# Hybrid convolution, attention and scan kernel: the attention's scores in float32 on two halves of the array's rows, its turned probabilities copied once, low parts on GpSimd, heads chained

## The chip, the cores and the metric

The kernel runs on 1 core of one Trainium2 chip. The metric is device time in microseconds, the median of several executions. All times of a trace are of one profiled execution, from its first to its last instruction (its span). The engines are TensorE (PE, with PEld for its weight loads), VectorE (DVE), ScalarE (ACT), GpSimd (POOL) and SyncE (SP), which here issues most DMAs.

## The reference, cut to what matters

Input is an image `x` of (2, 256, 64, 64) in float32. The change touches only the first of three layers; mamba, MLP and mixture of experts behind it stay as they are.

```python
gx = x.reshape(b * g, cq, h, w)                 # 8 heads of 64 channels, 4096 pixels
query, key_, value = (_gconv3x3(gx, w) for w in (qw, kw, vw))
gated = gx * sigmoid(g_h) * sigmoid(g_w)        # gates from the query's row and column means
qn = (gated - mean) * rsqrt(var + EPS) * gnw + gnb
scores = einsum('bgnc,bgmc->bgnm', qf, kf) / 16 # qf from qn, kf from key_: 4096 x 4096 a head
attn = softmax(scores, axis=-1)
ctx = einsum('bgnm,bgmc->bgnc', attn, vf)
```

## The kernel before, in words

Phases run one after another: `conv_phase`, `attention_phase`, `tokens_phase`, mamba, MLP, routing, experts, gather. Each engine has its own hand-written program in each phase, and semaphores tie them.

`conv_phase` loops over 4 pairs of heads (128 channels). PE makes k in 8 chunks of 512 columns, 9 taps each (L230), then v in the same way (L256), in float32. A float32 matmul shows as two records in the trace. `ps_k` has two buffers. k is split into three bfloat16 parts of falling size: ACT copies the high part (L291) and the middle one (L293), DVE makes the remainders (L395, L400). q (`gated`) is normalized by ACT (L316) and split in the same way, by ACT (L319), DVE (L429) and POOL (L163, L165); in the last pair ACT and DVE do POOL's part (L322, L433). Parts go to HBM as `q_split` and `k_split`, v as high and low halves in `v_split`.

`attention_phase` takes 8 heads of 32 tiles; a tile is 128 queries against 4096 keys. `load` brings ten half-height bfloat16 pieces of q and k and one of v for a head, for two heads ahead. The work of a tile in steps k = 0 to 7 (TG = 8 groups of 512 keys):

- PE `scores`: 8 chunks of 512 columns, each of three bfloat16 matmuls over all 128 rows (L534): the 64 channels stand twice in the rows, with different parts.
- DVE `copies` (L615): a chunk from `ps_s` (4 buffers) to `prob`, scaled, with its maximum; `maximum` (L620).
- ACT `exps` (L586): the exponential of 1024 columns, in place, with its sum.
- PE `transposes` (L543): four 128 x 128 blocks of `prob` into `ps_t` (2 buffers).
- ACT `his` (L592): bfloat16 high part; DVE `los` (L624): `ps_t` minus it.
- PE `values` (L554): 4 high and 4 low parts as weights, v moving, into `ps_o`; two steps behind the transposes.
- DVE `finish` (L628 to L635): division by the sum, into `o_head`.

Scores, copies and the first exponential belong to the tile after the one whose transposes run. The lists `SCORES_AT`, `EXPS_AT`, `MAX_AT` and `FINISH_AT` say in which step each piece stands. A head begins with all scores of its first tile and ends with an emptied pipeline.

Of the kernel before, what the change touches and what calls it, by code (L numbers as in the profile page):

```python
# [8 lines left out]
ALU = mybir.AluOpType  # L9
# [63 lines left out]
def conv_phase(nc, ctx, ident, x, qw, kw, vw, c1w, c1b, gnw, gnb, q_split, k_split, v_split):  # L73
# [49 lines left out]
    k_summed, k1_ready, kres_ready, k2_ready, k3_ready = (sem(n) for n in ("k_summed", "k1_ready", "kres_ready", "k2_ready", "k3_ready"))  # L123
    v_summed, v1_ready, v2_ready = sem("v_summed"), sem("v1_ready"), sem("v2_ready")
    q_ready, q1_ready, qres_ready, q2_ready, q3_ready = (sem(n) for n in ("q_ready", "q1_ready", "qres_ready", "q2_ready", "q3_ready"))
# [15 lines left out]
    with nc.Block() as block:  # L141
        @block.gpsimd
        def _(pool):
# [14 lines left out]
            def step(i, b, last_pair):  # L158

                if not last_pair:  # L160
                    pool.wait_ge(qres_ready, ONE + i + 1)
                    pool.wait_ge(q_stored, ONE + i * 48)
                    pool.tensor_copy(qp[1][:, :], resid[:, :]).then_inc(q2_ready, 1)  # L163
                    pool.wait_ge(q2_ready, ONE + i + 1)
                    pool.tensor_tensor(qp[2][:, :], resid[:, :], qp[1][:, :], ALU.subtract).then_inc(q3_ready, 1)  # L165
            pairs(pool, step)

        @block.sync
        def _(sp):
# [18 lines left out]
            def step(i, b, last):  # L188
                if not last:
                    sp.wait_ge(xn_ready, ONE + i + 1)  # L190
                    stand(sp, stood)
                    load(i + 1)
                sp.wait_ge(k3_ready, ONE + (i + 1) * NCH)
                sp.wait_ge(k2_ready, ONE + (i + 1) * NCH)
                stand(sp, stood)
                for n in range(3):
                    sp.dma_start(k_split[n, ds(i * P, P), :], kp[n][:, :]).then_inc(k_stored, 16)
# [4 lines left out]
                sp.wait_ge(q3_ready, ONE + i + 1)  # L202
                stand(sp, stood)
                for n in range(3):
# [3 lines left out]
            sp.wait_ge(k_stored, ONE + 48 * PAIRS)  # L208
            sp.wait_ge(v_stored, ONE + 16 * PAIRS)
            sp.wait_ge(q_stored, ONE + 48 * PAIRS)  # L210

        @block.tensor
        def _(pe):
# [6 lines left out]
            def step(i, b, last_pair):  # L220
                xpad = xpads[b]
                pe.wait_ge(xn_ready, ONE + i + 1)
                for c in range(NCH):
                    if c < 2:
                        pe.wait_ge(vc_ready, ONE + i * NCH)
                    else:
                        pe.wait_ge(kres_ready, ONE + i * NCH + c - 1)
# [15 lines left out]
                for c in range(NCH + 1):  # L243
# [5 lines left out]
                    if c < NCH:  # L249
                        if c < 2:  # L250
                            pe.wait_ge(kres_ready, ONE + i * NCH + NCH - 1 + c)
# [21 lines left out]
        def _(act):  # L273
# [12 lines left out]
            def step(i, b, last_pair):  # L286
                act.wait_ge(k_stored, ONE + i * 48)
# [29 lines left out]
                act.wait_ge(q_ready, ONE + i + 1)  # L317
                act.wait_ge(q_stored, ONE + i * 48)
                act.activation(qp[0][:, :], gated[:, :], ACT.Copy).then_inc(q1_ready, 1)  # L319
                if last_pair:  # L320
                    act.wait_ge(qres_ready, ONE + i + 1)
                    act.activation(qp[1][:, :], resid[:, :], ACT.Copy).then_inc(q2_ready, 1)  # L322
# [6 lines left out]
        def _(dve):  # L329
# [57 lines left out]
            def step(i, b, last_pair):  # L387
                link = Links(i + 1)
                dve.wait_ge(k_stored, ONE + i * 48)
                for c in range(NCH + 1):  # L390
                    if c < NCH:
                        dve.wait_ge(k1_ready, ONE + i * NCH + c + 1)
                        if c > 1:
                            dve.wait_ge(k3_ready, ONE + i * NCH + c - 1)
                        dve.tensor_tensor(kres[:, c % 2, :], ps_k[:, c % 2, :], kp[0][:, c * CH:(c + 1) * CH],  # L395
                                          ALU.subtract).then_inc(kres_ready, 1)
                    if c:
                        dve.wait_ge(k2_ready, ONE + i * NCH + c)
# [6 lines left out]
                for g in range(TILE_GROUPS):  # L405
# [21 lines left out]
                dve.wait_ge(q1_ready, ONE + i + 1)  # L427
                dve.wait_ge(q3_ready, ONE + i)
                dve.tensor_tensor(resid[:, :], gated[:, :], qp[0][:, :], ALU.subtract).then_inc(qres_ready, 1)  # L429
                if last_pair:  # L430
                    dve.wait_ge(q2_ready, ONE + i + 1)
                    dve.wait_ge(q_stored, ONE + i * 48)
                    dve.tensor_tensor(qp[2][:, :], resid[:, :], qp[1][:, :], ALU.subtract).then_inc(q3_ready, 1)  # L433
# [10 lines left out]
def attention_phase(nc, ctx, ident, q_split, k_split, v_split, attn_out):  # L444


# [7 lines left out]
    qa, qb, ka, kb, kc = ([sb(f"{n}{j}", [P, L], BF16) for j in range(2)] for n in ("q12_", "q13_", "k11_", "k22_", "k31_"))  # L454
    vv = [sb(f"v12_{j}", [P, QT, P], BF16) for j in range(2)]
    prob = [sb(f"prob{j}", [P, L]) for j in range(2)]
    hi, lo = sb("p_hi", [P, 2, CH], BF16), sb("p_lo", [P, 2, CH], BF16)
    mx, nmx = sb("mx", [P, 2, NCH]), sb("nmx", [P, 2])
# [3 lines left out]
    ps_s = ctx.enter_context(nc.psum_tensor("ps_s", [P, 4, CH], F32))  # L462
# [4 lines left out]
    s_ready, s_copied, max_ready, exp_ready = sem("s_ready"), sem("s_copied"), sem("max_ready"), sem("exp_ready")  # L467
    t_ready, hi_ready, lo_ready, pv_done = sem("t_ready"), sem("hi_ready"), sem("lo_ready"), sem("pv_done")
    o_ready, o_stored, fin_step = sem("o_ready"), sem("o_stored"), sem("fin_step")

    LOADS = 11
    SC = L // CH
    EC = SC // 2
    TG = L // CH
    scale = 1.0 / 16.0


    SCORES_AT = (0, 0, 1, 2, 3, 4, 5, 6)

    EXPS_AT = (0, 2, 4, 6)  # L480
    MAX_AT = 6
    FINISH_AT = 2

    def tiles(eng, head, step):

        step(head * QT, 0, 0, False, True)
        with eng.Fori(0, QT // 2 - 1) as it:
            for u in (1, 0):
                step(head * QT + it * 2 + 2 - u, it * 2 + 2 - u, u, True, True)
        step(head * QT + QT - 1, QT - 1, 1, True, False)  # L490

    def heads(eng, body):
        with eng.Fori(0, HEADS // 2) as hp:
            for j in range(2):
                body(hp * 2 + j, j, hp)

    start_semaphores()
    with nc.Block() as block:
        @block.sync
        def _(sp):  # L500
            def load(h, j):
                rows = ds(h * DH, DH)
                top, bottom = slice(0, DH), slice(DH, P)
                for dst, part, src in ((qa[j][top], 0, q_split), (qa[j][bottom], 1, q_split),
                                       (ka[j][top], 0, k_split), (ka[j][bottom], 0, k_split),
                                       (kb[j][top], 1, k_split), (kb[j][bottom], 1, k_split),
                                       (qb[j][top], 0, q_split), (qb[j][bottom], 2, q_split),
                                       (kc[j][top], 2, k_split), (kc[j][bottom], 0, k_split)):
                    sp.dma_start(dst, src[part, rows, :]).then_inc(loaded[j], 16)
                sp.dma_start(vv[j][:, :, :].rearrange("p t c -> p (t c)"), v_split[h]).then_inc(loaded[j], 16)  # L510

            def store(h, j):
                sp.wait_ge(o_ready, ONE + (h + 1) * QT + 1)
# [14 lines left out]
        def _(pe):  # L528
            def head(h, j, hp):
                def scores(g, t, u, c):  # L530

                    pe.wait_ge(s_copied, ONE + g * SC + c + 1)
                    for n, (a, b) in enumerate(((qa, ka), (qa, kb), (qb, kc))):
                        last = pe.matmul(ps_s[:, c % 4, :], a[j][:, ds(t * P, P)], b[j][:, c * CH:(c + 1) * CH],  # L534
# [1712 lines left out]
```

## Time and profile before

| what | us |
|---|---|
| median of 3 runs | 9130.96 (9113.76 to 9133.64) |
| profiled execution | 9120.24 |
| its span | 9118.2 |

The convolutions take the first 600 us, the attention runs from 658 to about 3840 us, the rest follows. PE is busy for 89% of the span, DVE for 76%, ACT for 56%, POOL for 42% (almost nothing of it in the attention). The busy time of PE includes what overlaps in its pipeline, so start-to-start distances tell more of its pace than durations. Rows of the timeline give start, duration, engine, line, operation and count; those of PE run longer than their pace.

### The profile page before, as it was taken

The page shows a single profiled execution, that of the slowest core. Times are in us where ns is not written, and L with a number is a line of the kernel's source. Part 1 is how long each engine was busy: PE and PEld are TensorE (multiplying, and loading weights), DVE is VectorE, ACT ScalarE, POOL GpSimd, SP SyncE. Part 2 cuts the span into 40 slices and gives each one's busy share as a digit, 9 for nine tenths or more (in the row PEclk, how much of TensorE's full clock was granted, in tenths as well). Part 3 has the DMA queues.
Part 4 walks back from the last instruction along what each step waited for, and adds up shares of the span by engine and source line. Part 5 has one row for each costly group of instructions (what it writes and reads, how often), then busy time and mean ns, then how long its engine had stood idle before and what let it go on. Part 6 is the DMA issues. An engine that isn't in the chain of part 4 may idle for free. (4 is left out here: it accounts for less than half of the span.)

```text
span 9118.2 us, 145832 instructions
## 1 busy us (share of the span) xinstructions
PE 8092.2 (89%) x44996; PEld 4779.7 (52%) x44996; DVE 6910.1 (76%) x11667; ACT 5070.7 (56%) x8536; POOL 3849.0 (42%) x1769
## 2 busy tenths in 40 slices
PE   8969999999999999858999999999999998684993
PEld 3436666666666666633444444444444443353883
DVE  3428888888888888748998899899999999561116
ACT  2227777777777777635666666666556665221223
POOL 1000000000000000019999999999999999332005
PEclk9989999999999999969999999999999999897996
DMA  1130101011010100041111111111111111233213
GB/s 66 60 115 0 33 0 33 0 33 32 0 33 0 33 0 5 30 164 63 66 65 65 65 65 65 60 65 65 61 63 58 63 65 60 102 130 117 74 54 118
DMA packets 177488, 512.23 MB, mean 56 GB/s; under 512 B 32790, under 2 KB 71348, under 8 KB 148912
## 3 DMA queue, kind: packets, MB, share of 16 engines
q1 hardware_dynamic: 162096, 467.73, 15.5%
q10 hardware_dynamic: 8960, 25.17, 0.7%
q0 software_dynamic: 6144, 16.33, 0.5%
q14 instruction: 209, 1.71, 0.1%
q8 instruction: 79, 1.29, 0.1%
HBM read 377.49 MB, written 132.12 MB: 56 GB/s over the span
## 5 line engine op out<-in xcount | busy, mean ns | idle before, releaser
L1426 DVE TENSOR_TENSOR_SCAN hh<-mb_ps_da,state,hh 128x512 f32<-128x512 f32 x2048 | 2491.2, 1266 | 127.6 <-POOL hh L1339 73.1
L1339 POOL TENSOR_TENSOR hh<-dtx,bb 128x1024 f32<-128x1024 f32 x1024 | 2399.3, 2368 | 226.4 <-PE mb_ps_y L1088 221.8
L1229 ACT ACTIVATE mb_ps_da<-dt,amat 128x512 f32<-128x512 f32 x2048 | 1393.1, 686 | 1346.2 <-DVE hh L1426 1337.6
L1088 PE MATMUL mb_ps_y<-hh,ident 128*128 128x512 f32 x4096 | 1983.8, 612 | 18.3 <-POOL hh L1345 12.7
L534 PE MATMUL ps_s<-k,q 128*128 128x512 bf16 x6144 | 1618.3, 381 | 79.3 <-DMA v<-v_split 69.3
L624 DVE TENSOR_TENSOR p_lo<-ps_t,p_hi 128x512 bf16<-128x512 f32 x2048 | 1408.9, 688 | 330.4 <-ACT p_hi L592 329.7
L592 ACT ACTIVATE p_hi<-ps_t 128x512 bf16<-128x512 f32 x2048 | 1212.3, 592 | 754.1 <-PE ps_t L543 751.1
L1316 POOL MEMSET keep<- 128x17 f32 x1 | 0.1, 114 | 3502.6 <-POOLq L54 3502.6
L615 DVE TENSOR_SCALAR_CACHE_REDUCE prob<-ps_s 128x512 f32<-128x512 f32 x2048 | 1376.2, 682 | 61.5 <-PE ps_s L534 46.4
L543 PE MATMUL ps_t<-ident,prob 128*128 128x128 f32 x8192 | 1299.0, 281 | 9.4 <-ACT prob L586 9.4
L1088 PEld LDWEIGHTS mb_ps_y<-hh,ident 128*128 128x128 f32 x4096 | 792.9, 196 | 967.9 <-issue 858.3
L586 ACT ACTIVATE prob<-prob,nmx 128x1024 f32<-128x1024 f32 x1024 | 1170.5, 1143 | 135.8 <-DVE nmx L620 106.8
L1433 DVE TENSOR_TENSOR hh<-hh,mb_ps_c 128x1024 f32<-128x1024 f32 x768 | 923.5, 1202 | 263.2 <-PE mb_ps_c L1077 232.0
L554 PE MATMUL ps_o<-v,p_hi 128*128 128x128 bf16 x8192 | 979.5, 221 | 55.6 <-DVE p_lo L624 29.1
L554 PEld LDWEIGHTS ps_o<-v,p_hi 128*128 128x128 bf16 x8192 | 727.8, 98 | 484.3 <-DVE p_lo L624 335.1
L554 PE MATMUL ps_o<-v,p_lo 128*128 128x64 bf16 x8192 | 916.9, 193 | 0.0
L543 PEld LDWEIGHTS ps_t<-ident,prob 128*128 128x128 f32 x8192 | 863.0, 141 | 16.5 <-ACT prob L586 11.7
L534 PEld LDWEIGHTS ps_s<-k,q 128*128 (+1 forms) x6144 | 593.4, 98 | 430.1 <-issue 90.3
L554 PEld LDWEIGHTS ps_o<-v,p_lo 128*128 128x128 bf16 x8192 | 722.2, 98 | 144.9
L1345 POOL TENSOR_TENSOR hh<-hh,cc 128x1024 f32<-128x1024 f32 x256 | 606.4, 2369 | 8.7 <-ACT state L1238 8.7
L1077 PE MATMUL mb_ps_c<-xbc,pick 128*128 128x512 bf16 x768 | 302.4, 394 | 266.3 <-DVE hh L1433 265.1
L1038 PE MATMUL mb_ps_p<-mb_u,win 128*128 128x512 f32 x1024 | 503.7, 617 | 15.4 <-DMA win<-in_L_attn_in_proj_w 15.4
(229 smaller groups left out, 8272.9 us busy)
## 6 DMA issues: line engine op xcount, KB each, us to landing
bb<-mb_bc SPq DMA_DIRECT2D x128, 1024.0 KB, 4.6
cc<-mb_bc SPq DMA_DIRECT2D x256, 256.0 KB, 3.1
k<-k_split SPq DMA_DIRECT2D x48, 512.0 KB, 15.2
q<-q_split SPq DMA_DIRECT2D x32, 512.0 KB, 16.6
mb_u<-u SPq DMA_DIRECT2D x32, 512.0 KB, 3.2
m_dirs<-mo SPq DMA_DIRECT2D x32, 512.0 KB, 8.3
ex_w<-in_L_ffn_w SPq DMA_DIRECT2D x16, 1024.0 KB
k_split<-k_part SPq DMA_DIRECT2D x12, 1024.0 KB
```

The costliest lines, as they stand in the source:

```text
L534: last = pe.matmul(ps_s[:, c % 4, :], a[j][:, ds(t * P, P)], b[j][:, c * CH:(c + 1) * CH], start=(n == 0), stop=(n == 2))
L543: last = pe.transpose(ps_t[:, k % 2, m * P:(m + 1) * P], prob[u][:, (4 * k + m) * P:(4 * k + m + 1) * P], ident[:, :])
L554: last = pe.matmul(ps_o[:, u, 0:cols], part[:, k % 2, m * P:(m + 1) * P], vv[j][:, 4 * k + m, 0:cols], start=(k == 0 and m == 0 and n == 0 ...
L586: act.activation(prob[u][:, cs], prob[u][:, cs], ACT.Exp, bias=nmx[:, u:u + 1], accum_out=rs[:, u, c:c + 1]).then_inc(exp_ready, 1)
L592: act.activation(hi[:, k % 2, :], ps_t[:, k % 2, :], ACT.Copy).then_inc(hi_ready, 1)
L615: dve.tensor_scalar(prob[u][:, c * CH:(c + 1) * CH], ps_s[:, c % 4, :], scale, -FLT_MAX, ALU.mult, ALU.max, accum_out=mx[:, u, c:c + 1]).t ...
L624: dve.tensor_tensor(lo[:, k % 2, :], ps_t[:, k % 2, :], hi[:, k % 2, :], ALU.subtract).then_inc(lo_ready, 1)
L1088: last = pe.matmul(ps_y[:, kk, :], ident[:, :], hh[:, r % RING, kk, :], start=(r % S == 0), stop=(r % S == S - 1))
L1229: act.activation(ps_da[:, exp_bank(e), :], dt[:, j, blk, :], ACT.Exp, scale=amat[:, j, blk, r % S:r % S + 1]).then_inc(da_ready, 1)
L1339: pool.tensor_tensor(hh[:, r % RING], dtx[:, j, half(r // S)], bb[:, r % S, :].unsqueeze(1).broadcast_to([P, HK, CH]), ALU.mult).then_inc( ...
L1426: dve.tensor_tensor_scan(h, a, h, state[:, s.j, q % S, blk:blk + 1], ALU.mult, ALU.add).then_inc(scanned, 1)
L1433: dve.tensor_tensor(hh[:, r % RING], hh[:, r % RING], ps_c[:, :].unsqueeze(1).broadcast_to([P, HK, CH]), ALU.mult).then_inc(hc_dve, 1)
```

## The change

In `conv_phase`, k is copied once in float32 (`kimg`), q is stored as `gated` in float32, and all splitting of both is gone. The v path is as before.

In `attention_phase`:

- A head's k lies in `kf`: even chunks of 512 keys in rows 0 to 63, odd ones in rows 64 to 127. q stands in both halves. A score chunk is one float32 matmul over 64 rows, and two of them, on the two halves, make a pair with one semaphore. The program gives them tiles of 64 x 128 of the array.
- `ps_s` is two buffers of two banks; DVE copies 1024 columns at a time, 4 times a tile.
- Turned probabilities are copied once, in float32, to a ring of four (`pt`), by ACT in steps 0, 1, 3, 4, 6 and by DVE in 2, 5, 7. The high part is the upper half of each float32 word, read in place with a step of two (`hi_view`). POOL subtracts it for the low part.
- `values` runs three steps behind; the scores stand in steps 0 and 3, two pairs each.
- POOL copies 128 columns of q for the tile after next into `qcur`.
- The loop over heads has no empty pipeline at a head's end: the last tile of a head makes the scores of the next head's first.

```diff
@@ conv_phase, ACT
-                    act.activation(kp[0][:, cs], ps_k[:, c % 2, :], ACT.Copy).then_inc(k1_ready, 1)
-                    act.wait_ge(kres_ready, ONE + i * NCH + c + 1)
-                    act.activation(kp[1][:, cs], kres[:, c % 2, :], ACT.Copy).then_inc(k2_ready, 1)
+                    act.activation(kimg[:, cs], ps_k[:, c % 2, :], ACT.Copy).then_inc(k_ready, 1)
...
@@ conv_phase, SP
-                for n in range(3):
-                    sp.dma_start(q_split[n, ds(i * P, P), :], qp[n][:, :]).then_inc(q_stored, 16)
+                sp.dma_start(q_full[ds(i * P, P), :], gated[:, :]).then_inc(q_stored, 16)
...
@@ attention_phase
+    ON_ACT, ON_DVE = (0, 1, 3, 4, 6), (2, 5, 7)
+    PAIRS_AT, COPY_AT, TOTAL_AT, MAX_AT, FINISH_AT = (0, 0, 3, 3), (0, 1, 3, 4), 2, 4, 5
+    EXPS_AT = (6, 0, 2, 4)
+    Q_AT = 4
+    hi_view = pt[:, :, :].bitcast(BF16)
...
@@ SP
+                for half in range(2):
+                    part = slice(DH * half, DH * half + DH)
+                    sp.dma_start(kf[j][part], k_full[rows, :].rearrange("d (c two n) -> d two c n", two=2, n=CH)[:, half]).then_inc(loaded[j], 16)
+                    sp.dma_start(qf[j][part], q_full[rows, :]).then_inc(loaded[j], 16)
...
@@ PE
+            def scores(g, u, j, p):
+                pe.wait_ge(s_copied, ONE + g * PAIR + p + 1)
+                for half in range(2):
+                    rows = slice(DH * half, DH * half + DH)
+                    last = pe.matmul(ps_s[:, p % 2, half, :], qcur[u][rows, :], kf[j][rows, p, :], start=True, stop=True)
+                last.then_inc(s_ready, 1)
...
+                    his = hi_view[:, k % RING, 2 * m * P + 1:2 * (m + 1) * P:2]
+                    los = lo[:, k % RING, m * P:(m + 1) * P]
+                    pe.matmul(ps_o[:, u, 0:P], his, vv[j][:, 4 * k + m, :], start=(k == 0 and m == 0), stop=False)
...
@@ ACT
+            def turn(s, k):
+                act.wait_ge(t_ready, ONE + s.g * TG + k + 1)
+                act.wait_ge(pv_done, ONE + s.g * TG + k + 1)
+                act.activation(pt[:, k % RING, :], ps_t[:, k % 2, :], ACT.Copy).then_inc(pt_act, 1)
+            def step(s):
                 for k in range(TG):
+                    if k in ON_ACT:
+                        turn(s, k)
+                    for c in range(1, PAIR):
+                        if EXPS_AT[c] == k:
+                            exps(s.g, s.u, c)
+                    if EXPS_AT[0] == k and s.after:
+                        exps(s.g + 1, 1 - s.u, 0)
...
@@ POOL
+                pool.tensor_tensor(lo[:, k % RING, :], pt[:, k % RING, :], hi_view[:, k % RING, 1::2], ALU.subtract).then_inc(lo_ready, 1)
...
@@ DVE
+                dve.tensor_scalar(prob[u][:, 2 * p * CH:2 * (p + 1) * CH], ps_s[:, p % 2, :, :].rearrange("p a n -> p (a n)"), scale, -FLT_MAX,
+                                  ALU.mult, ALU.max, accum_out=mx[:, u, p:p + 1]).then_inc(s_copied, 1)
```

Two places in the programs' order. First PE, inside the loop over a head's tiles, around step 0 of a tile and the start of step 1; `ps_t` is the target of transposes, `ps_s` of scores, `ps_o` of values. Before:

```order
L543 MATMUL ps_t<-ident,prob1 128x128 [waits lo_ready,exp_ready]
L543 MATMUL ps_t<-ident,prob1 128x128 x3
L532 REGISTER_ALU
L534 MATMUL ps_s<-k11_0,q12_0 128x512 [waits s_copied]
L534 MATMUL ps_s<-k22_0,q12_0 128x512
L534 MATMUL ps_s<-k31_0,q13_0 128x512
L549 REGISTER_ALU
L554 MATMUL ps_o<-v12_0,p_hi 128x128 [waits lo_ready]
```

After, from the end of step 0's values on:

```order
L552 REGISTER_ALU
L516 ISA [waits q_ready]
L519 MATMUL ps_s<-k_head0,q_tile0 128x512 [waits s_copied]
L519 MATMUL ps_s<-k_head0,q_tile0 128x512
L516 REGISTER_ALU
L519 MATMUL ps_s<-k_head0,q_tile0 128x512 [waits s_copied]
L519 MATMUL ps_s<-k_head0,q_tile0 128x512
L483 REGISTER_ALU [waits exp_ready]
L527 MATMUL ps_t<-ident,prob1 128x128 [waits pt_dve]
L527 MATMUL ps_t<-ident,prob1 128x128 x3
```

Three bfloat16 matmuls in each step have become four float32 ones at once, in two of eight steps; the other six have transposes and values alone. Second ACT. Before, steps 3 to 6 of a tile (`p_hi` is the high part):

```order
L592 ACTIVATE p_hi<-ps_t 128x512 [waits pv_done,t_ready]
L590 REGISTER_ALU
L592 ACTIVATE p_hi<-ps_t 128x512 [waits pv_done,t_ready]
L586 ACTIVATE prob,rs<-prob,nmx 128x1024
L590 REGISTER_ALU
L592 ACTIVATE p_hi<-ps_t 128x512 [waits pv_done,t_ready]
L590 REGISTER_ALU
L592 ACTIVATE p_hi<-ps_t 128x512 [waits pv_done,t_ready]
L584 REGISTER_ALU
L586 ACTIVATE prob,rs<-prob,nmx 128x1024 [waits max_ready]
```

After (`p_turned` is the float32 copy), one tile from step 0 to step 6:

```order
L580 ACTIVATE p_turned<-ps_t 128x512 [waits pv_done,t_ready]
L574 ACTIVATE prob,rs<-prob,nmx 128x1024
L580 ACTIVATE p_turned<-ps_t 128x512 [waits pv_done,t_ready]
L574 ACTIVATE prob,rs<-prob,nmx 128x1024
L580 ACTIVATE p_turned<-ps_t 128x512 [waits pv_done,t_ready] x2
L574 ACTIVATE prob,rs<-prob,nmx 128x1024
L580 ACTIVATE p_turned<-ps_t 128x512 [waits pv_done,t_ready]
L574 ACTIVATE prob,rs<-prob,nmx 128x1024 [waits max_ready]
```

Three of the eight copies have left ACT; the exponentials keep their places behind the copies of steps 0, 1, 4 and 6.

## Rows read from the trace of the kernel before

**Rows 1.** Busy time by stage: columns as named in the row's head.
```profile
core 0: us, PE busy (x) PEld busy (x) DVE busy (x) ACT busy (x) POOL busy (x), PEclk, DMA share, GB/s
800.00:1000.00 200.00, 198.45 (x1970) 139.51 (x1970) 176.31 (x474) 148.88 (x263) 0.00 (x0) 1.00 0.00 0
```

**Rows 2.** Timeline of PE in the attention: start us, us, operation, count.
```profile
1000.89 0.63 PE L543 MATMUL ps_t<-ident,prob 128*128 128x128 f32 x4
1001.36 0.81 PE L534 MATMUL ps_s<-k,q 128*128 128x512 bf16 x3
1002.01 0.22 PE L554 MATMUL ps_o<-v,p_hi 128*128 128x128 bf16 x1
...
1002.35 0.63 PE L543 MATMUL ps_t<-ident,prob 128*128 128x128 f32 x4
```

**Rows 3.** Waits in the attention, 600 to 3900 us: total, times, longest.
```profile
PEld ps_o L554 <- DVE p_lo L624: 335.1, 792, 1.2
```

**Rows 4.** Timeline at the first tile of the first and second head.
```profile
666.82 1.15 ACT L586 ACTIVATE prob<-prob,nmx 128x1024 f32<-128x1024 f32 x1 [36.39 <-DVE nmx L620]
...
668.12 0.66 PE L543 MATMUL ps_t<-ident,prob 128*128 128x128 f32 x4 [0.97 <-ACT prob L586]
...
668.81 0.60 ACT L592 ACTIVATE p_hi<-ps_t 128x512 bf16<-128x512 f32 x1 [0.75 <-PE ps_t L543]
...
669.30 1.14 ACT L586 ACTIVATE prob<-prob,nmx 128x1024 f32<-128x1024 f32 x1
...
1063.80 0.66 PE L543 MATMUL ps_t<-ident,prob 128*128 128x128 f32 x4 [0.97 <-ACT prob L586]
```

**Rows 5.** Timeline of PE in the convolutions, float32 matmuls of v and of k.
```profile
130.71 7.89 PE L256 MATMUL ps_k<-xpad,wv 128*128 128x512 f32 x18
138.44 0.60 PE L264 MATMUL ps_v<-ident,v_chunk 128*128 128x128 f32 x4
...
192.25 48.13 PE L230 MATMUL ps_k<-xpad,wk 128*128 128x512 f32 x108 [4.19 <-DVE k_resid L395]
```

**Rows 6.** Timeline in mamba: matmuls on 16 rows between ones on 128.
```profile
4387.00 0.38 PE L1077 MATMUL mb_ps_c<-xbc,pick 128*128 128x512 bf16 x1
...
4387.31 1.98 PE L1038 MATMUL mb_ps_p<-xf,wdt 16*128 16x512 f32 x4
...
4387.84 0.18 PEld L1038 LDWEIGHTS mb_ps_p<-xf,wdt 16*128 16x128 f32 x1 [0.24 <-issue]
...
4389.22 0.30 PEld L1088 LDWEIGHTS mb_ps_y<-hh,ident 128*128 128x128 f32 x2 [0.76 <-DVE hh L1433]
```

**Rows 7.** Timeline of DVE in the attention.
```profile
1003.57 0.68 DVE L615 TENSOR_SCALAR_CACHE_REDUCE prob<-ps_s 128x512 f32<-128x512 f32 x1
...
1004.18 0.69 DVE L624 TENSOR_TENSOR p_lo<-ps_t,p_hi 128x512 bf16<-128x512 f32 x1
```

**Rows 8.** Groups on POOL: busy us, mean ns; idle before.
```profile
L1615 POOL TENSOR_TENSOR ml_m<-ml_m,ml_back 128x1024 f32<-128x1024 f32 x16 | 43.4, 2714 | 16.6 <-DMA ml_m<-m_dirs 16.6
L1352 POOL TENSOR_TENSOR xf<-xf,xbc 64x512 f32<-64x512 f32 x32 | 37.0, 1155 | 72.3 <-ACT xbc L1201 65.9 <-POOL hh L1339 6.2
```

**Rows 9.** Groups on PE and PEld, 0 to 4600 us: weight loads of low parts and transposes.
```profile
L543 PEld LDWEIGHTS ps_t<-ident,prob 128*128 128x128 f32 x8192 | 863.0, 141 | 16.5 <-ACT prob L586 11.7 <-issue 2.8
L554 PEld LDWEIGHTS ps_o<-v,p_hi 128*128 128x128 bf16 x8192 | 727.8, 98 | 484.3 <-DVE p_lo L624 335.1 <-issue 2.1
```

**Rows 10.** Timeline between convolutions and attention.
```profile
599.75 3.62 ACT L319 ACTIVATE q_part<-gated 128x4096 bf16<-128x4096 f32 x1
...
616.02 1.78 SPq L205 DMA_DIRECT2D q_split<-q_part  x3
629.14 1.11 SPq L509 DMA_DIRECT2D q<-q_split  x2
...
658.15 9.00 PE L534 MATMUL ps_s<-k,q 128*128 128x512 bf16 x30 [69.30 <-DMA v<-v_split]
```

More of the change, by code:

```diff
@@ L474, in attention_phase @@
+    t_ready, pt_act, pt_dve, lo_ready, pv_done = sem("t_ready"), sem("pt_act"), sem("pt_dve"), sem("lo_ready"), sem("pv_done")
+    o_ready, o_stored, fin_step, stood = sem("o_ready"), sem("o_stored"), sem("fin_step"), sem("at_stood")
+    LOADS = 5
+    PAIR = 4
     TG = L // CH
+    LAG = 3
     scale = 1.0 / 16.0
[L478 to L490, printed above, removed]
@@ new lines, in tiles, with heads @@
+    def tiles(eng, h, j, hp, step, opening, closing):
+        step(Tile(h, j, hp, 0, 0, opening, closing, first=True))
+        step(Tile(h, j, hp, 1, 1, opening, closing))
+        with eng.Fori(1, QT // 2 - 1) as it:
+            for u in range(2):
+                step(Tile(h, j, hp, it * 2 + u, u, opening, closing))
+        step(Tile(h, j, hp, QT - 2, 0, opening, closing))
+        step(Tile(h, j, hp, QT - 1, 1, opening, closing, last=True))
+    def heads(eng, step):
+        tiles(eng, 0, 0, 0, step, True, False)
+        tiles(eng, 1, 1, 0, step, False, False)
+        with eng.Fori(1, HEADS // 2 - 1) as hp:
+            for j in range(2):
+                tiles(eng, hp * 2 + j, j, hp, step, False, False)
+        tiles(eng, HEADS - 2, 0, HEADS // 2 - 1, step, False, False)
+        tiles(eng, HEADS - 1, 1, HEADS // 2 - 1, step, False, True)
@@ L497, in attention_phase, with turned @@
+    def turned(eng, g, k):
+        if k < 0:
+            g, k = g - 1, k + TG
+        if k in ON_ACT:
+            eng.wait_ge(pt_act, ONE + g * len(ON_ACT) + ON_ACT.index(k) + 1)
+        else:
+            eng.wait_ge(pt_dve, ONE + g * len(ON_DVE) + ON_DVE.index(k) + 1)
     start_semaphores()
@@ L578, in _, with transposes @@
-            heads(pe, head)
+            def scores(g, u, j, p):
[4 more added lines that the diff above has]
+                last.then_inc(s_ready, 1)
+            def transposes(s, k):
+                pe.wait_ge(exp_ready, ONE + s.g * PAIR + k // 2 + 1)
+                turned(pe, s.g, k - 2)
+                for m in range(4):
+                    last = pe.transpose(ps_t[:, k % 2, m * P:(m + 1) * P],
+                                        prob[s.u][:, (4 * k + m) * P:(4 * k + m + 1) * P], ident[:, :])
+                last.then_inc(t_ready, 1)
@@ new lines, in step @@
+            def step(s):
+                for k in range(TG):
+                    transposes(s, k)
+                    if k >= LAG:
+                        values(s.g, s.u, s.j, k - LAG)
+                    elif s.before:
+                        values(s.g - 1, 1 - s.u, s.jb, TG - LAG + k)
+                    if s.after:
+                        if k == 0:
+                            pe.wait_ge(q_ready, ONE + s.g + 2)
+                            if s.next_head:
+                                pe.wait_ge(loaded[s.ja], ONE + (s.hpa + 1) * 16 * LOADS)
+                        for p in range(PAIR):
+                            if PAIRS_AT[p] == k:
+                                scores(s.g + 1, 1 - s.u, s.ja, p)
+                if not s.after:
+                    for k in range(LAG):
+                        values(s.g, s.u, s.j, TG - LAG + k)
@@ L580, in _ @@
+            pe.wait_ge(loaded[0], ONE + 16 * LOADS)
+            pe.wait_ge(q_ready, ONE + 1)
+            for p in range(PAIR):
+                scores(0, 0, 0, p)
+            heads(pe, step)
         @block.scalar
@@ new lines, in step @@
+            def step(s):
+                for k in range(TG):
+                    if k == TOTAL_AT and s.before:
+                        total(s.g - 1, 1 - s.u)
+                    if s.after:
+                        for p in range(PAIR):
+                            if COPY_AT[p] == k:
+                                copies(s.g + 1, 1 - s.u, p)
+                        if k == MAX_AT:
+                            maximum(s.g + 1, 1 - s.u)
+                    if k in ON_DVE:
+                        turn(s, k)
+                    if k == FINISH_AT and s.before:
+                        if s.oh_again:
+                            dve.wait_ge(o_stored, ONE + (s.h - 1) * 16)
+                        finish(s.g - 1, s.tb, 1 - s.u, s.jb)
+                if not s.after:
+                    total(s.g, s.u)
+                    finish(s.g, s.t, s.u, s.j)
@@ L667, in tokens_phase @@
+            for t, v in ((s_copied, 2), (pv_done, 4), (o_ready, 2)):
+                dve.sem_inc(t, v)
+            for p in range(PAIR):
+                copies(0, 0, p)
+            maximum(0, 0)
+            heads(dve, step)
 def tokens_phase(nc, ctx, ident, x, attn_out, t1, u1):
```

273 lines of the change are left out of this document (95 added, 178 removed).

## The prediction

> **What bounds the kernel now.** The page's slices and the busy time by stage come first. In the attention PE is busy for 198.5 of 200 us at a granted clock of 1.00, DVE for 176, ACT for 149, POOL for none [rows 1]. The stretch holds 1970 matmuls, a tile has 24 + 32 + 64 = 120, so a tile takes 200 x 120 / 1970 = 12.18 us. Next the timeline of PE. Four transposes take 0.47 us from start to start (1000.89 to 1001.36), three score matmuls 0.65 and eight value matmuls 0.34 [rows 2]. A step is 1.46 us, a tile 11.68, and 0.5 us a tile is waiting. The table of waits names it: PE for DVE's low part, 335 us in the attention, 1.3 us a tile in PEld's terms, part of it under running matmuls [rows 3]. So PE's work is the bound, with DVE close behind. A head, from its first transposes to the next head's, takes 1063.80 - 668.12 = 395.7 us [rows 4], that is 12.36 a tile; 32 x 12.18 = 389.8, so the emptied pipeline costs 5.9 us a head. Eight heads are 3165 us of the span of 9118.2. Whatever the attention gains or loses comes from the time of a tile, times 256.
>
> **Scores.** Out go 24 bfloat16 matmuls, 5.2 us a tile. In come 8 float32 matmuls, two passes each. A float32 pass of 512 columns takes 0.429 us: 18 of them from 130.71 to 138.44 [rows 5]. One after the other, 16 passes are 6.87 us, more than what goes out. The halves pay only if both run at once, and no row of before shows two matmuls on different rows. I take it that PE starts them in program order: first pass and second pass of the lower half, then both of the upper half. The lower half's second pass must wait for its first, the upper half's first pass can then run beside it, and its second pass beside the next pair's first. A burst of two pairs then takes 5 slots of 0.429, 2.15 us, instead of 8 (3.43) or 4 (1.72).
>
> **Change of the array's tiles.** A burst stands between matmuls over 128 rows. The trace has a like case in mamba, 16-row matmuls between 128-row ones. The bfloat16 matmul before them starts at 4387.00 and should hand over after 0.22 us (the pace in [rows 2]); the next starts at 4387.31, 0.09 late. Four passes should end at 4387.31 + 4 x 0.429 = 4389.03; the next starts at 4389.22, 0.19 late [rows 6]. The first pass there takes 0.53 us (the third load of weights comes at 4387.84), 0.10 more than 0.43: its weights are not loaded ahead. So a change costs 0.09 of emptying and 0.10 of exposed load, 0.19, and a burst has two, 0.39. It becomes 2.54 us. The bound below is one change free (2.34), above 0.2 more a burst, for a second exposed load of 0.105 us [rows 9] at each change.
>
> The Trainium skill, TensorEngine Tiling, Key Properties, says that changing the tiling mode drains the TensorE; it speaks against this change, and the trace agrees with its 0.19 us. By the figures of the Trainium skill, TensorE: Matmul & The Clock Gate (a drain of 128 cycles, a load of P / 1.2 ns), a change is 0.05 + 0.11 = 0.16 us, an estimate that would give 30 us less in all than the row.
>
> **Transposes and values.** Eight times 0.47 and 0.34 us stay, 6.48 us a tile. The weights of the high part are now read with a step of two. A bfloat16 load takes 98 ns but is paced at about 43 (eight in 0.34 us), a float32 one 141 ns, 105 ns of busy time each (863 us over 8192) [rows 2, 9]. If the step costs nothing, values stay at 0.34; if the four high loads go at 0.105, a group grows by up to 4 x (0.105 - 0.043) = 0.25 us. I take nothing, since type and count are those of the bfloat16 row.
>
> **DVE, ACT and POOL.** DVE paces a 512-column copy from PSUM at 0.61 us (1003.57 to 1004.18) [rows 7]. Four of 1024 are at most 4.9 us, three turned copies 1.8, sums, division and maximum some 1.2 as before: 7.9 us a tile instead of 176 / 200 x 12.18 = 10.7. ACT keeps four exponentials (1.14) and drops from eight copies to five (0.49), 7.0 us [rows 4]. POOL gets eight subtractions of 512 columns. The nearest row is 1.155 us for 512 float32 columns; with another engine beside it a 1024-column one took 2.71, so at most 1.36 [rows 8]. That is 9.2 to 10.9 us, and a small copy of q. None of them is above the time of a tile below.
>
> **The chain that decides.** In a tile, scores now stand in steps 0 and 3 alone, so between the transposes of steps 4, 6 and the next tile's 0 there are only 2 x 0.81 = 1.62 us of PE work each. On ACT, the exponential that step 6 needs stands behind the copy of step 4, and the next tile's first one behind the copy of step 6. The start of a head shows this chain with nothing in its way: transposes at 668.12, copy at 668.81 (0.69), next exponential at 669.30 (0.49), and exponential to transposes from 666.82 to 668.12 (1.30) [rows 4]. That is 2.48 us twice, 4.96, where PE has 3.24 us of work. Before, the scores of steps 5 and 6 filled it. So a tile takes the work up to step 4's transposes, 4 x 0.81 + 2 bursts, and the chain: 3.24 + 5.08 + 4.96 = 13.28 us; 1.7 us of it is PE waiting for ACT. POOL keeps up: its low part of step 4 is ready about 1.9 us after that copy starts, and values need it 3 us after.
>
> **Around it.** In three passages between pairs PE waited 4.19 us for the split of k, behind ACT's and DVE's split of q [rows 5]; k is now released by one copy, which stands behind the 3.8 us normalization alone, while PE has 15 us of chunks: -12.6. The last q is ready at 599.75 instead of 616.02: -16.3 [rows 10]. Its store is 2.1 MB, not 3.1, about -1. The first head's load took 658.15 - 629.14 = 29 us for 6.3 MB [rows 10]; 4.2 MB at this rate are 19.4: -9.6. The first tile has longer copies in two buffers, and the end one more step of lag and POOL: +3.5 together. That is -36. The emptied pipelines at seven heads' ends go too (41 us); they are inside the 3165.
>
> **The sum.** 256 x 13.28 = 3400, less 3165, is +235; with -36 the span is 9118.2 + 199 = 9317 us, and 2 us lie around it: 9319. The profiled execution is 10.7 us below the median; I keep **9319**, about +2%. Break-even is at (3165 + 36) / 256 = 12.50 us a tile, bursts of 2.15 us: five slots without any change cost. The case's own range, with bursts of 2.34 to 2.74, is 9217 to 9421.
>
> **Rivals.**
> - **Four slots.** The halves run side by side from their first pass. A burst is 1.72 + 0.39 = 2.11, a tile 12.42, the time 9099 (-0.2%), and with one change free 2 x 0.19 less, 9000. For it: different rows share nothing that the trace shows. Against: program order. The Trainium skill, TensorE: Matmul & The Clock Gate, Part 3, has matmuls on different row groups start some 4 ns apart, but none overtake another; no run here shows it. Chance 0.26.
> - **No overlap: the change doesn't do what it says.** Bursts of 8 slots, 3.43 + 0.39 = 3.82: a tile of 15.84, the time 9974, +9%. For it: no row shows an overlap, and a float32 pass already takes two cycles a column. It decides from a burst over 2.8 us. Chance 0.14.
> - **Dearer weights.** The high part's loads with a step of two add 0.25 us in each of steps 0 to 3 (the others lie in the chain's waits): 14.3 us a tile, the time 9575. POOL at over 1.5 us a subtraction would end near it. Chance 0.12.
>
> **How the numbers follow.** The forecast has 0.48. The range runs from 8990, the four slots at their cheapest, to 9600, the dearer weights, and leaves out the case without overlap. The slower cases hold 0.48 + 0.14 + 0.12, of which 0.03 fall near break-even; of the four slots two thirds or more lie below -0.2%. About 0.2% is what a measurement of this kernel can tell from no change. Faster 0.23, same 0.06, slower 0.71.
>
> **What would show it.** In the timeline of PE after: the start of a pair's third pass beside or behind the second; bursts of 2.5 us; two waits of 0.8 us a tile for ACT's `prob`; the loads of high parts at 98 ns; POOL's subtractions near 1.16 us. The forecast fails if bursts are under 2.1 or over 2.8 us, or if the chain's 2.48 us are shorter in the middle of a head than at its start.

## The result and the profile after

The changed kernel takes 9089.52 us (median of 7 runs, 9085.61 to 9104.2) against 9128.98 us (9113.76 to 9134.25) for the kernel before in the same series. The ratio is 0.9961, with a 95% interval of 0.9951 to 0.9971. It is faster by 0.4%, little, but the interval leaves out 1, where 9319 us, 2% slower, was forecast. The profiled execution has a span of 9087.5 us at a mean granted clock of 0.951.

The page of the kernel after, its head and its first part:

```profile
span 9087.5 us, 139266 instructions
PE 7752.1 (85%) x42791; PEld 4630.8 (51%) x42948; DVE 6045.7 (67%) x8270; ACT 4600.2 (51%) x7731; POOL 5971.0 (66%) x4067
```

Busy time by stage, of the kernel after; it answers to [rows 1], with the same columns. PE is busy for 176 of 200 us and not 198: for about an eighth of the attention PE now stands idle. DVE went from 176 to 124, POOL from 0 to 137.

```profile
800.00:1000.00 200.00, 176.29 (x1810) 127.88 (x1810) 123.82 (x258) 119.27 (x211) 136.53 (x146) 1.00 0.00 0
```

**One tile.** The timeline of PE after, the score and transpose lines alone, through one whole tile (step 0 starts at 1005.84, the next tile's at 1018.09):

```profile
1005.84 0.66 PE L527 MATMUL ps_t<-ident,prob 128*128 128x128 f32 x4 [0.67 <-ACT prob L574]
...
1006.77 1.99 PE L519 MATMUL ps_s<-k_head,q_tile 64*128 64x512 f32 x8
...
1008.69 0.66 PE L527 MATMUL ps_t<-ident,prob 128*128 128x128 f32 x4
...
1009.52 0.63 PE L527 MATMUL ps_t<-ident,prob 128*128 128x128 f32 x4
...
1010.33 0.63 PE L527 MATMUL ps_t<-ident,prob 128*128 128x128 f32 x4
...
1013.15 0.66 PE L527 MATMUL ps_t<-ident,prob 128*128 128x128 f32 x4
...
1015.62 0.66 PE L527 MATMUL ps_t<-ident,prob 128*128 128x128 f32 x4 [0.66 <-ACT prob L574]
...
1018.09 0.66 PE L527 MATMUL ps_t<-ident,prob 128*128 128x128 f32 x4 [0.67 <-ACT prob L574]
```

Read it in three pieces. A burst (the score matmuls of one step) is 8 records, two pairs with two passes for each matmul, and takes 1008.69 - 1006.77 = 1.92 us. That is 4 slots of 0.43, the time of one pass, and 0.20. The weight loads of this burst show where the 0.20 lies:

```profile
1006.77 0.30 PEld L519 LDWEIGHTS ps_s<-k_head,q_tile 64*128 64x128 f32 x4
1007.31 0.19 PEld L519 LDWEIGHTS ps_s<-k_head,q_tile 64*128 64x128 f32 x2 [0.23 <-issue]
1007.74 0.19 PEld L519 LDWEIGHTS ps_s<-k_head,q_tile 64*128 64x128 f32 x2 [0.24 <-issue]
```

The first slot is 0.54 us, so 0.11 of it is a load that nothing hides; the last two slots end at 1007.74 + 0.86 = 1008.60, 0.09 ahead of the transposes. The loads come in twos: the single records of PE's passes start in pairs too, some 0.01 us apart (0.43 in `same_half` below, where both matmuls of a pair use one half).

From step 0's transposes to step 4's it is 1013.15 - 1005.84 = 7.31 us, which is 4 x 0.81 and 4.07 for two bursts: 2.04 each. From step 4's transposes to step 6's and from there to the next tile's are two links of the chain through ACT, with a wait for its `prob` in each, 2.47 + 2.47 us. The tile is 12.25 us here, in a stretch that the program has written out. The same lines further on, where the loop runs, for steps 0, 4, 6 and the next tile's 0:

```profile
1303.00 0.65 PE L527 MATMUL ps_t<-ident,prob 128*128 128x128 f32 x4 [0.74 <-ACT prob L574]
...
1310.30 0.66 PE L527 MATMUL ps_t<-ident,prob 128*128 128x128 f32 x4
...
1312.85 0.65 PE L527 MATMUL ps_t<-ident,prob 128*128 128x128 f32 x4 [0.74 <-ACT prob L574]
...
1315.40 0.65 PE L527 MATMUL ps_t<-ident,prob 128*128 128x128 f32 x4 [0.76 <-ACT prob L574]
```

Here the links are 2.55 us and the tile is 12.40. The mean of all 255 distances, from 621.09 to the start of the last tile at 3788.47, is 12.42 us.

The wait on ACT is the chain that was foreseen. The timeline of ACT after, just ahead of the first tile above, with the copies of steps 4 and 6 and the exponential behind each; then the exponential behind step 4's copy in the loop:

```profile
1001.60 0.60 ACT L580 ACTIVATE p_turned<-ps_t 128x512 f32<-128x512 f32 x1 [2.25 <-PE ps_t L527]
1002.09 1.14 ACT L574 ACTIVATE prob<-prob,nmx 128x1024 f32<-128x1024 f32 x1
...
1004.07 0.60 ACT L580 ACTIVATE p_turned<-ps_t 128x512 f32<-128x512 f32 x1 [0.74 <-PE ps_t L527]
1004.56 1.14 ACT L574 ACTIVATE prob<-prob,nmx 128x1024 f32<-128x1024 f32 x1
```
```profile
1311.49 1.14 ACT L574 ACTIVATE prob<-prob,nmx 128x1024 f32<-128x1024 f32 x1
```

PE's transposes at 1005.84 come 1.28 us after the start of the exponential that they need; in the loop it is 1312.85 - 1311.49 = 1.36.

The table of waits after, 600 to 3900 us (total, times, longest), answers to [rows 3]. The wait for DVE's low part is gone; in its place 512 waits, two a tile, for the exponentials:

```profile
PE ps_t L527 <- ACT prob L574: 383.3, 512, 2.8
```

Groups of the page after (busy us, mean ns, idle before), answering to [rows 8] and [rows 9]. POOL's subtraction takes 1039 ns. The high part's weights, read with a step of two, load in 98 ns, as the packed ones did.

```profile
L611 POOL TENSOR_TENSOR p_lo<-p_turned 128x512 bf16<-128x512 f32 x2048 | 2107.1, 1039 | 1027.7 <-ACT p_turned L580 958.1
L539 PEld LDWEIGHTS ps_o<-v,p_turned 128*128 128x128 bf16 x8192 | 749.2, 98 | 1.1 <-POOL p_lo L611 1.1
```

**Where the 31 us of the span came from.** The attention gave nothing. The first head was 395.7 us [rows 4], and 32 tiles of 12.42 are 397.4. But the first head does not stand for all: from first transposes to first transposes, the seven distances before are 395.7, 400.6, 395.4, 402.0, 395.6, 400.8 and 395.9 us, 398.0 in the mean, and after they are 396.2 to 399.7, 397.5 in the mean. In each of the three long ones DVE's copy waits for the store of an earlier head's output, as here (timeline of DVE before):

```profile
1457.57 0.69 DVE L615 TENSOR_SCALAR_CACHE_REDUCE prob<-ps_s 128x512 f32<-128x512 f32 x1 [4.85 <-DMA attn_out<-o_head]
```

From the first transposes to the first matmul of the tokens it was 3190.2 us (to 3858.32) and is now 3192.8 (to 3813.88). All of the gain lies ahead of the attention: its first transposes start at 621.09 instead of 668.12 [rows 4], 47.0 us earlier. The timeline after, of PE's matmuls of k in the second pair and of its first scores, and of SP's store of the last q and first load of the attention (to be held against [rows 5] and [rows 10]):

```profile
172.42 61.97 PE L214 MATMUL ps_k<-xpad,wk 128*128 128x512 f32 x144
...
579.52 0.33 SPq L189 DMA_DIRECT2D q_full<-gated  x1
...
590.73 0.57 SPq L493 DMA_DIRECT2D k_head<-k_full  x1
...
612.07 4.62 PE L519 MATMUL ps_s<-k_head,q_tile 64*128 64x512 f32 x12 [43.52 <-POOL q_tile L621]
```

The 144 matmuls of k run without a break and end about 6.0 us earlier than before (234.2 against 240.2). The load's issue moves from 629.14 to 590.73, 38.4 us. Three passages between pairs are 20.3 of them (6.0, 6.9 and 7.4: PE's first matmul of q in the last pair starts at 498.35 and not 518.66), the end of the last q 16.2, its store 1.9. The load then takes 612.07 - 590.73 = 21.3 us instead of 29.0, which is 7.7.

Of the 47.0 us, 16 are lost again behind: 2.6 in the attention, and most of the rest in mamba, which the change does not touch. The 768 multiplications of its state, first and last start, before, after and in two of the kernels below (`halves_apart`, then `chain_off`):

```profile
L1433 DVE TENSOR_TENSOR hh<-hh,mb_ps_c x768: 1192/1196/1223, 4078.9 to 7799.5; 128x1024 f32<-128x1024 f32 x192
```
```profile
L1449 DVE TENSOR_TENSOR hh<-hh,mb_ps_c x768: 1191/1196/1223, 4035.5 to 7765.8; 128x1024 f32<-128x1024 f32 x192
```
```profile
L1453 DVE TENSOR_TENSOR hh<-hh,mb_ps_c x768: 1190/1195/1223, 4043.8 to 7760.0; 128x1024 f32<-128x1024 f32 x192
```
```profile
L1449 DVE TENSOR_TENSOR hh<-hh,mb_ps_c x768: 1190/1196/1223, 3606.3 to 7340.7; 128x1024 f32<-128x1024 f32 x192
```

That is 3720.6, 3730.3, 3716.2 and 3734.4 us for the same instructions. The 10 us between before and after lie inside this scatter of single executions, and are no effect that the profiles could show. The medians, 39.5 us apart, lie between the 47 and the 31.

### The profile page after: what moved, and what is told of

Same layout as the page of the kernel before. It is cut to its first block and busy times, and to the rows that moved or that the text cites. A ratio compares the mean times of both kernels' runs of the same rounds, so it can differ in the third digit from the quotient of the medians.

```text
span 9087.5 us, 139266 instructions
## 1 busy us (share of the span) xinstructions
PE 7752.1 (85%) x42791; PEld 4630.8 (51%) x42948; DVE 6045.7 (67%) x8270; ACT 4600.2 (51%) x7731; POOL 5971.0 (66%) x4067
## 5 line engine op out<-in xcount | busy, mean ns | idle before, releaser
L611 POOL TENSOR_TENSOR p_lo<-p_turned 128x512 bf16<-128x512 f32 x2048 | 2107.1, 1039 | 1027.7 <-ACT p_turned L580 958.1
L1104 PE MATMUL mb_ps_y<-hh,ident 128*128 128x512 f32 x4096 | 1974.9, 610 | 19.8 <-POOL hh L1361 12.8
L629 DVE TENSOR_SCALAR_CACHE_REDUCE prob<-ps_s 128x1024 f32<-128x1024 f32 x1024 | 1213.4, 1222 | 959.2 <-PE ps_s L519 959.2
L527 PE MATMUL ps_t<-ident,prob 128*128 128x128 f32 x8192 | 1318.5, 284 | 387.0 <-ACT prob L574 383.3
L580 ACT ACTIVATE p_turned<-ps_t 128x512 f32<-128x512 f32 x1280 | 762.3, 596 | 1285.7 <-PE ps_t L527 1285.7
L519 PE MATMUL ps_s<-k_head,q_tile 64*128 64x512 f32 x4096 | 1022.1, 617 | 44.0 <-POOL q_tile L621 43.5
L539 PE MATMUL ps_o<-v,p_turned 128*128 128x128 bf16 x8192 | 971.3, 220 | 0.8 <-POOL p_lo L611 0.8
L539 PEld LDWEIGHTS ps_o<-v,p_turned 128*128 128x128 bf16 x8192 | 749.2, 98 | 1.1 <-POOL p_lo L611 1.1
L639 DVE COPY p_turned<-ps_t 128x512 f32<-128x512 f32 x768 | 531.2, 692 | 239.9 <-PE ps_t L527 234.6
L1054 PE MATMUL mb_ps_p<-xpre,cwd 128*128 128x512 f32 x1024 | 504.6, 617 | 44.7 <-DVE cwd L1478 18.5
L519 PEld LDWEIGHTS ps_s<-k_head,q_tile 64*128 64x128 f32 x4096 | 353.6, 186 | 328.1 <-issue 242.2
```

Of the source, the lines that this page charges most:

```text
L519: last = pe.matmul(ps_s[:, p % 2, half, :], qcur[u][rows, :], kf[j][rows, p, :], start=True, stop=True)
L527: last = pe.transpose(ps_t[:, k % 2, m * P:(m + 1) * P], prob[s.u][:, (4 * k + m) * P:(4 * k + m + 1) * P], ident[:, :])
L539: pe.matmul(ps_o[:, u, 0:P], his, vv[j][:, 4 * k + m, :], start=(k == 0 and m == 0), stop=False)
L611: pool.tensor_tensor(lo[:, k % RING, :], pt[:, k % RING, :], hi_view[:, k % RING, 1::2], ALU.subtract).then_inc(lo_ready, 1)
L629: dve.tensor_scalar(prob[u][:, 2 * p * CH:2 * (p + 1) * CH], ps_s[:, p % 2, :, :].rearrange("p a n -> p (a n)"), scale, -FLT_MAX, ALU.mult ...
L1054: last = pe.matmul(out, lhsT, rhs, start=start, stop=stop)
```

## The experiments

The trace after already said that a burst is four slots. What remained was whether that is overlap of the halves, what decides it, what a change of the array's tiles costs, and whether the chain on ACT is really what holds the attention at its old time. `same_half`, `full_rows`, `halves_apart` and `four_bursts` were executed once each, `full_rows` and `four_bursts` on another chip than the others (the kernel before took 9126.12 us there, once), so their times are held beside the mean tile of their traces: the distance of the first transposes of neighbouring tiles, over 255 of them.

**Both halves on the same rows.** `same_half` takes the scores of both chunks from rows 0 to 63, `full_rows` takes them over all 128 rows, so that each score also holds the other chunk's product; all else is the same work.

```diff
@@ PE scores, same_half
-                    rows = slice(DH * half, DH * half + DH)
+                    rows = slice(0, DH)
@@ PE scores, full_rows
-                    rows = slice(DH * half, DH * half + DH)
+                    rows = slice(0, P)
```

> Of the changed kernel: both score matmuls of a pair take the lower 64 rows, so the odd key chunks' scores are computed from the even ones (this part of the computation is changed). Bursts of two pairs hold 4 float32 matmuls of two passes as before, but all on the same rows. Theory 'the two halves run at once': bursts grow from 4 to 8 slots of 0.43 us, a tile from 12.42 to 15.86 us, the time from 9090 to about 9970 us. Rival 'a pass over 64 rows is simply cheaper, whatever half it is on': bursts stay at 1.9 us and the time at 9090 us.

It took 9978.59 us, 889 more than after; the kernel before, on that chip, 9116.83. Its timeline of PE in the loop, and the same stretch of `full_rows`:

```profile
1302.46 0.63 PE L527 MATMUL ps_t<-ident,prob 128*128 128x128 f32 x4
...
1303.37 3.70 PE L519 MATMUL ps_s<-k_head,q_tile 64*128 64x512 f32 x8
...
1307.00 0.66 PE L527 MATMUL ps_t<-ident,prob 128*128 128x128 f32 x4
...
1307.83 0.64 PE L527 MATMUL ps_t<-ident,prob 128*128 128x128 f32 x4
```
```profile
1304.27 0.63 PE L527 MATMUL ps_t<-ident,prob 128*128 128x128 f32 x4
...
1305.08 3.68 PE L519 MATMUL ps_s<-k_head,q_tile 128*128 128x512 f32 x8
...
1308.59 0.60 PE L527 MATMUL ps_t<-ident,prob 128*128 128x128 f32 x4
1309.37 0.63 PE L527 MATMUL ps_t<-ident,prob 128*128 128x128 f32 x4
```

A burst on one half is 3.63 us, eight slots and 0.20. So a 64-row pass is not cheaper in itself; the 1.7 us a burst that the changed kernel has less come from two halves at once. 889 / 512 = 1.74 us a burst says the same from the runs.

> Of the changed kernel: both score matmuls of a pair run over all 128 rows (each adds the scores of an even and an odd key chunk; this part of the computation is changed). The bursts have 8 slots on shared rows, as with both on the lower half (9979 us there), but the array's tiles never change. Theory 'a burst pays for two changes of the array's tiles, 0.31 us by the rows of the changed kernel': a tile 0.62 us shorter than there, the time about 9820 us; with the 0.39 us of the forecast about 9780 us. Rival 'changes cost nothing': 9979 us.

`full_rows` took 9830.97 us. Its bursts have no change of tiles. From the transposes ahead of a burst to the second ones behind it, it needs 1309.37 - 1304.27 = 5.10 us, `same_half` 1307.83 - 1302.46 = 5.37. The two changes of a burst, in and out, cost 0.27 us together by the rows, and (9978.6 - 9831.0) / 512 = 0.29 by the runs. The mean tile is 15.86 us in `same_half` and 15.31 in `full_rows`, 0.28 for each of two bursts.

**Program order of the halves.** `halves_apart` issues both lower matmuls of a burst and then both upper ones, once both buffers are free. If PE started passes in program order, the upper half could join only at the fourth slot, and a burst would take seven slots or more.

```diff
@@ PE scores
-                pe.wait_ge(s_copied, ONE + g * PAIR + p + 1)
+                if p % 2:
+                    return
+                pe.wait_ge(s_copied, ONE + g * PAIR + p + 2)
                 for half in range(2):
                     rows = slice(DH * half, DH * half + DH)
-                    last = pe.matmul(ps_s[:, p % 2, half, :], qcur[u][rows, :], kf[j][rows, p, :], start=True, stop=True)
-                last.then_inc(s_ready, 1)
+                    for pp in (p, p + 1):
+                        last = pe.matmul(ps_s[:, pp % 2, half, :], qcur[u][rows, :], kf[j][rows, pp, :], start=True, stop=True)
+                        if half:
+                            last.then_inc(s_ready, 1)
```

> Of the changed kernel, the program order inside a burst: lower half of pair 0, lower half of pair 1, upper half of pair 0, upper half of pair 1. Theory 'each half takes its passes whenever its rows are free, whatever stands ahead in program order': bursts stay at 4 slots (1.92 us to the next transposes), the time within 0.3% of 9090 us. Rival 'PE starts passes in program order and only the passes of two neighbouring matmuls on different halves are taken in turn': bursts of 6 or 7 slots, 2.8 to 3.2 us, a tile 1.7 to 2.6 us longer, the time 9520 to 9760 us.

It took 9089.27 us, the time of the kernel after. Its timeline, PE's burst and its weight loads:

```profile
1003.18 1.99 PE L522 MATMUL ps_s<-k_head,q_tile 64*128 64x512 f32 x8
...
1005.10 0.66 PE L531 MATMUL ps_t<-ident,prob 128*128 128x128 f32 x4
```
```profile
1003.17 0.31 PEld L522 LDWEIGHTS ps_s<-k_head,q_tile 64*128 64x128 f32 x4
...
1003.71 0.20 PEld L522 LDWEIGHTS ps_s<-k_head,q_tile 64*128 64x128 f32 x2 [0.23 <-issue]
...
1004.14 0.20 PEld L522 LDWEIGHTS ps_s<-k_head,q_tile 64*128 64x128 f32 x2 [0.23 <-issue]
```

The burst is again 1.92 us, and 1.93 in the mean of all 510 bursts. Loads come in twos, from the second slot on 0.43 apart, though in the program four passes of the lower half now stand ahead of the first upper one. So each half takes its next pass when its own rows are free, and the other half's passes ahead of it in the program don't hold it.

**The chain on ACT.** `exp3_early` moves one exponential out of one link; `chain_off` takes them out of both, and puts the second burst a step earlier, so that its copies are ready.

```diff
@@ exp3_early
-    EXPS_AT = (6, 0, 2, 4)
+    EXPS_AT = (6, 0, 2, 3)
@@ chain_off
-    PAIRS_AT, COPY_AT, TOTAL_AT, MAX_AT, FINISH_AT = (0, 0, 3, 3), (0, 1, 3, 4), 2, 4, 5
-    EXPS_AT = (6, 0, 2, 4)
+    PAIRS_AT, COPY_AT, TOTAL_AT, MAX_AT, FINISH_AT = (0, 0, 2, 2), (0, 1, 3, 4), 2, 4, 5
+    EXPS_AT = (5, 0, 1, 2)
```

> Of the changed kernel, the last exponential of a tile stands in ACT's order behind the copy of step 3 instead of that of step 4. Theory 'the chain copy, exponential, transposes sets the time of a tile': one of the two chains (2.48 us against 1.62 us of PE work) is broken, the other stays; a tile falls by 0.86 us, the time to about 8870 us. Rival 'PE's waits for ACT are only where another bound (POOL, DVE) shows': no change, 9090 us.

> Of the changed kernel, exponentials behind the copies of steps 0, 1 and at step 2, the next tile's first one at step 5, and the second pair of score pairs in step 2. Theory of the chain: both links are gone and PE's own work sets the time, 6.5 + 2 x 2.02 = 10.5 us a tile and a little, so about 10.7 us; the time falls by 256 x 1.7 = 440 us to about 8650 us. Rival 'DVE's copies, now further behind the scores, or POOL with 8 x 1.04 us and a copy of q take over': a tile of 11.5 us or more, 8850 us or more.

`exp3_early` took 8859.33 us, 0.9716 of the kernel before (0.97 to 0.9732), `chain_off` 8661.62 us, 0.9492 (0.9476 to 0.9508). Against the kernel after that is 230 and 428 us, 0.90 and 1.67 us a tile, for changes that remove no work. Busy time by stage of `chain_off`:

```profile
1000.00:1200.00 200.00, 200.00 (x2089) 145.32 (x2086) 144.44 (x301) 138.00 (x244) 154.99 (x168) 1.00 0.00 0
```

PE shows no gap in its busy time, and 200 us hold 2089 matmuls, where the kernel after has 1810. The mean tile is 10.74 us. It is not yet PE's work alone: in the table of waits from 650 to 3350 us the weight loads wait for POOL's low part, a little in most tiles.

```profile
PEld ps_o L539 <- POOL p_lo L611: 40.9, 185, 0.2
```

In the stretch of its timeline below no step waits for `prob` any longer; step 4 to step 6 takes two plain steps:

```profile
1006.47 0.64 PE L527 MATMUL ps_t<-ident,prob 128*128 128x128 f32 x4
...
1007.28 0.63 PE L527 MATMUL ps_t<-ident,prob 128*128 128x128 f32 x4
...
1008.09 0.64 PE L527 MATMUL ps_t<-ident,prob 128*128 128x128 f32 x4
```

So the chain was what stood between the change and a gain of 5%. This is the version to keep: the order of the exponentials belongs to the change.

**Four short bursts.** `four_bursts` is `chain_off` with one pair a step instead of two. The slots are the same, the changes of tiles twice as many.

```diff
-    PAIRS_AT, COPY_AT, TOTAL_AT, MAX_AT, FINISH_AT = (0, 0, 2, 2), (0, 1, 3, 4), 2, 4, 5
+    PAIRS_AT, COPY_AT, TOTAL_AT, MAX_AT, FINISH_AT = (0, 1, 2, 3), (0, 1, 3, 4), 2, 4, 5
```

> The kernel with the chain broken (8662 us), with its score pairs one by one in steps 0, 1, 2 and 3, so four bursts of one pair instead of two of two. Theory of the changes: two more bursts of 0.31 us of overhead, a tile 0.62 us longer, the time about 8820 us. Rival 'changes are free, and pairs spread evenly let DVE's copies follow sooner': 8660 us or less.

It took 8811.84 us, 150 more than `chain_off`: 150 / 512 = 0.29 us for each further burst, the figure from `full_rows` again. The mean tiles, 11.32 and 10.74 us, say 0.29 too. A short burst in its trace, from its start to the next transposes (two slots would be 0.86):

```profile
1005.42 1.13 PE L519 MATMUL ps_s<-k_head,q_tile 64*128 64x512 f32 x4
...
1006.48 0.66 PE L527 MATMUL ps_t<-ident,prob 128*128 128x128 f32 x4
```

## Why the prediction was wrong, step by step

- **What bounds the kernel: right.** PE's work did, and after the change the time of a tile alone said what the attention is worth.
- **Scores: the step that failed.** "I take it that PE starts them in program order" gave a burst of five slots. It is four. A float32 matmul's second pass waits only for its own half's first, and the two halves don't wait for each other, whatever the order in the program. This is 0.43 us a burst and 220 us in all. The case with four slots stood as a rival with a chance of 0.26. What spoke against it was the order of the program, which no row had shown to bind matmuls on different rows. The Trainium skill, TensorE: Matmul & The Clock Gate, Part 3, has matmuls on different row groups overlap, with some 4 ns between their starts, and start and end in program order. `halves_apart` agrees with the overlap; with an order kept between the halves its burst of 1.92 us does not.
- **Change of the array's tiles: the mechanism right, the term too large.** Forecast 0.39 us a burst. Measured, 0.27 by the rows and 0.29 by the runs, with some 0.05 of a burst that is there without a change too. In the sum a burst takes 2.04 - 1.72 = 0.32 over its slots; 0.07 less than forecast is 36 us. The forecast had an emptying of 0.09 and an exposed load of 0.10 at each end. In the burst at 1006.77 the way in costs 0.12 (the step ahead of it should end at 1005.84 + 0.81) and a load of 0.11, the way out 0.09, and the step behind it only 0.02 (0.83 for 0.81). So the term too many is the exposed load on the way out.
- **Transposes and values: right.** A step without a burst is 0.81 us (1009.52 to 1010.33 in the tile above), and the high part's loads stayed at 98 ns. The rival with dearer weights falls.
- **DVE, ACT and POOL: right.** By the shares in 800 to 1000 us, a tile of 12.4 us holds 7.7 us of DVE, 7.4 of ACT and 8.5 of POOL (forecast 7.9, 7.0 and 9.2 to 10.9). POOL is below its range, since a subtraction takes 1.04 us and not 1.155 or more. None binds.
- **The chain: right, and a little short.** Both links stand where they were foreseen. They are 2.47 us where the head start showed 2.48, but 2.55 inside the loop, so 5.10 a tile instead of 4.96: 36 us more. The difference lies between the exponential's start and the transposes, 1.36 us in the loop against 1.28 outside; register instructions of the loop may be it, which no run shows. `exp3_early` and `chain_off` confirm the place and the size (0.92 and 1.68 us off the mean tile).
- **Around it: right in sign, too small.** Up to the first scores the terms were 12.6 + 16.3 + 1 + 9.6 = 39.5 us; measured were 20.3 + 16.2 + 1.9 + 7.7 = 46.1. The passages were mis-sized: they gave 6.0, 6.9 and 7.4 us and not 4.19 each. Besides the waiting, the matmuls behind it went slowly: 108 of them at 0.429 us are 46.3, and the first such row took 240.22 - 192.25 = 48.0. The load gave 7.7 instead of 9.6.
- **The heads of before: read from one.** "Eight heads are 3165 us" takes the first head for all. The second, fourth and sixth were 4.9 to 6.3 us longer, with DVE's wait of 4.9 to 5.0 us for a store in each; together the seven distances are 16 us more than seven times the first.
- **The sum.** A tile was to take 13.28 us. Bursts of 2.04 instead of 2.54, twice, are -1.00, and the chain is +0.14: 12.42, the measured mean. 256 x 0.86 = 220 us. Ahead of the first transposes 47.0 us came out where the terms gave about 37.5 (39.5, less some 2 for the first tile): 9.5. From the end of the 256th tile time to the tokens' first matmul it is 13.3 us, where the 3165 leave 24.6 before: 16.1 of these are the long heads, 8.5 the end itself. That is 11.3 less where 1.5 more was forecast: 12.8. The phases behind the attention took 13.7 us longer, the other way. Together 228.6 of the 229.5 us between the spans, 9317 and 9087.5. Break-even was put at 12.50 us a tile, and the kernel came out just below it. The rival with four slots gave 9099. It came within 10 us by luck in part, because its smaller errors cancel: the change of tiles (36 us too much) against the chain (36 too little), and the long heads and the earlier start against the slower phases behind.

So the change took 1.70 us a tile out (from 398.0 / 32 = 12.44, with the emptied pipelines, to the 10.74 of `chain_off`) and gave 1.68 back as waiting on ACT. By the order of the programs, the scores in steps 5 and 6 had covered that wait before.

## What to carry to other kernels

When scores, or any work that PE does between two dependent steps, are bunched to save changes of the array's tiles, look at what this work had covered: the chain of another engine that it hid sets the time from then on, and moving one instruction in that engine's order may be worth more than the change itself. Two float32 matmuls with half the rows each can share the array fully, as they did here in bursts of four and of two; price the change at both ends of a burst, and count how many there are. Where a forecast rests on an assumption that no row shows (here an order), the case without it deserves as much weight, or a small test of its own before the whole is priced. And where a time is multiplied by eight heads, read more than one of them.

## What the runs showed of the hardware

- Two float32 matmuls of 512 columns on different 64 rows take the time of one, 4 passes in two slots of 0.43 us (1.92 us for a burst of 8 against 3.63 on the same rows), in either program order.
- Going to 64-row tiles and back costs 0.27 to 0.29 us together, when 128-row matmuls stand on both sides (`same_half` against `full_rows`, `four_bursts` against `chain_off`).
- A wait of 4.19 us in the convolutions cost more than itself. In 188 to 200 us PE was granted a mean clock of 0.86 before, between the two levels of 1.2 and 2.4 GHz; in the kernel after, without the wait, it is 1.00. First before, then after:

```profile
188.00:200.00 12.00, 7.81 (x16) 3.53 (x16) 6.62 (x4) 1.75 (x3) 8.26 (x2) 0.86 0.00 0
```
```profile
188.00:200.00 12.00, 12.00 (x30) 5.27 (x29) 3.91 (x7) 1.19 (x2) 0.00 (x0) 1.00 0.60 229
```

- The weights of the high part, every second bfloat16 of 128 columns, load in 98 ns, as packed ones did in the kernel before.
